# Query norms, denominators and the expansion of their reciprocals on 32-wide groups of the TensorE array

**Profiler page.** One profiled execution on the slowest core, in us unless ns is written; L12 is line 12 of the kernel. 1 busy time (PEld: TensorE's weight loads), 2 busy tenths in 40 slices (PEclk: granted clock), 3 DMA queues, 4 the chain that ended last, 5 costly groups with the idle time before them and its releaser, 6 DMA issues.

```text
span 795.4 us, 9697 instructions; the slowest of 8 cores (787.3 to 795.4 us)
## 1 busy us (share of the span) xinstructions
PE 757.2 (95%) x3785; PEld 346.0 (43%) x3856; DVE 266.4 (33%) x322; ACT 210.3 (26%) x277; POOL 23.5 (3%) x33
## 2 busy tenths in 40 slices
PE   3889999989988999999999999999999999999997
PEld 1345454554433334444444444444444444444443
DVE  2455444234444588843310301302203103113013
ACT  1243434343544443333012021031030120220210
POOL 3000000000000000000000000000000000000000
PEclk9899999999989899999999999999999999999999
DMA  9996003085300033330005160033240042603013
GB/s 118 158 164 97 1 1 107 3 145 172 105 1 1 0 54 54 54 53 1 1 1 84 23 105 1 1 53 54 28 80 0 1 62 44 106 27 159 27 53 159
DMA packets 29179, 46.88 MB, mean 59 GB/s; under 512 B 1472, under 2 KB 15808, under 8 KB 29136
## 3 DMA queue, kind: packets, MB, share of 16 engines
q0 software_dynamic: 22240, 29.46, 24.0%
q1 hardware_dynamic: 6896, 16.80, 6.0%
HBM read 67.33 MB, written 8.39 MB: 95 GB/s over the span
## 4 chain that ended last, share of the span: by engine, by line
PE 91%; DMA 4%; ACT 2%; issue 1%; DVE 1%; POOL 1%; ACTq 0%; DVEq 0%; POOLq 0%
PE PA L165 30%; PE PB L165 22%; PE PD L165 19%; PE PC L165 16%; DMA wv_bf<-wqkvT 4%; PE PB L341 1%; PE PC L304 1%; ACT v_c L523 1%; PE PC L251 1%; DVE M_bf L757 0%; PE PB L315 0%; ACT rE L567 0%; ACT q_c L547 0%; POOL wk_bf L944 0%; POOL xst L944 0%
## 5 line engine op out<-in xcount | busy, mean ns | idle before, releaser
L165 PE MATMUL PC<-wq_bf,qt_sb 128*128 128x512 bf16 x502 | 115.2, 379 | 0.5
L165 PE MATMUL PA<-u,qt_sb 128*128 128x512 bf16 x501 | 115.0, 379 | 0.6
L165 PE MATMUL PB<-u,qt_sb 128*128 128x512 bf16 x503 | 114.9, 379 | 0.5
L165 PE MATMUL PD<-wq_bf,qt_sb 128*128 128x512 bf16 x502 | 114.9, 379 | 0.5
L671 ACT ACTIVATE wq_bf<-PB,b_sb 128x1024 bf16<-128x1024 f32 x32 | 35.6, 1113 | 265.9 <-PE PB L165 265.9
L931 DVE TENSOR_TENSOR x_sb<-x_sb,PC 128x1024 f32<-128x1024 f32 x24 | 29.3, 1222 | 200.1 <-PE PC L165 200.1
L165 PEld LDWEIGHTS PC<-wq_bf,qt_sb 128*128 128x128 bf16 x512 | 50.2, 98 | 60.3
L165 PEld LDWEIGHTS PD<-wq_bf,qt_sb 128*128 128x128 bf16 x512 | 50.2, 98 | 60.3
L165 PEld LDWEIGHTS PA<-u,qt_sb 128*128 128x128 bf16 x512 | 50.0, 98 | 60.5
L165 PEld LDWEIGHTS PB<-u,qt_sb 128*128 128x128 bf16 x512 | 50.0, 98 | 60.5
L165 PE MATMUL PB<-wv_bf,u 128*128 128x512 bf16 x247 | 56.7, 379 | 8.8 <-ACT v_c L523 5.9
(11 more groups left out here) (97 smaller groups left out, 529.2 us busy)
## 6 DMA issues: line engine op xcount, KB each, us to landing
qt_sb<-w POOLq DMA_DIRECT2D x16, 1024.0 KB, 8.7
x_sb<-xT SPq DMA_DIRECT2D x4, 2048.0 KB, 11.0
outT<-ostg SPq DMA_DIRECT2D x16, 512.0 KB, 2.6
xst<-xT POOLq DMA_DIRECT2D x3, 1024.0 KB, 28.2
wk_bf<-wqkvT POOLq DMA_DIRECT2D x2, 1024.0 KB, 19.5
wv_bf<-wqkvT POOLq DMA_DIRECT2D x1, 2048.0 KB, 34.7
wq_bf<-wqkvT POOLq DMA_DIRECT2D x1, 2048.0 KB, 39.6
woutT_bf<-woutT POOLq DMA_DIRECT2D x1, 2048.0 KB, 17.5
```

The source lines that it names most:

```text
L165: return t.matmul(out, lhsT, rhs, start=k == 0, stop=k == n - 1)
```

**Old kernel.**

- time, median of 3 runs: 797.81 us (794.28 to 922.83)
- the profiled execution's own time: 797.43 us
- its span on the slowest core (core 0): 795.4 us
- spans of the eight cores: 787.3 to 795.4 us
- mean granted TensorE clock: 0.987 (core 0) to 0.996
- busy: TensorE matmul, weight load: 757.2 us (95%), 346.0 us (43%)
- busy: VectorE, ScalarE, GpSimd: 266.4, 210.3, 23.5 us
- chain that ended last: TensorE 91%, DMA 4% (the value weights), ScalarE 2%

**Reference program.**

```python
def _feature_map(x, rf):
    proj = jnp.einsum('bhnd,fd->bhnf', x, rf) / jnp.sqrt(jnp.float32(NUM_FEATURES))
    norm = jnp.linalg.norm(x, axis=-1, keepdims=True)
    return jnp.exp(proj - norm)
...
q_prime = _feature_map(q, random_features)        # 16 heads of 64
k_prime = _feature_map(k, random_features)
kv = jnp.einsum('bhnf,bhnd->bhfd', k_prime, v)
normalizer = jnp.einsum('bhnf,bhf->bhn', q_prime, k_prime.sum(axis=2))
out = jnp.einsum('bhnf,bhfd->bhnd', q_prime, kv)
out = out / (normalizer[..., None] + 1e-06)
...
x = x + attention(layernorm(x))
x = x + relu(layernorm(x) @ W1 + b1) @ W2 + b2
```

**Modification.** The squared norms and the denominators get an array of 128 rows in place of 16. Piece j goes to output rows 32g to 32g + 31, with g = j mod 4, and only two matmuls (j and j + 4) add up in one group, where eight added up before. In its group piece j's two heads come out in rows of their own (pieces j and j + 4 share the group), each repeated eight times so that all 32 rows are filled. All that follows, the logarithm and exponentials on ScalarE, the addition and the reciprocals on VectorE and the copy to bf16, runs on 128 partitions in place of 16, with the same 512 elements on each. The expansion of piece p reads the 32 rows of its own group as 32 rows of the array, where it read all 16 rows before. A new constant array `obq` is loaded ahead of the random features; the expansion's constants grow from 16 x 1024 to 128 x 1024; the copies of the denominators' columns are four in place of two. In the list of semaphores `d_obq` is new, and the host passes `obq` along.

```diff
@@ -47,7 +47,8 @@
     obk = nc.dram_tensor("obk", [128, 128], F32, kind="ExternalInput").ap()
-    expf_h = nc.dram_tensor("expf", [16, 1024], F32, kind="ExternalInput").ap()
+    expf_h = nc.dram_tensor("expf", [128, 1024], F32, kind="ExternalInput").ap()
+    obq_h = nc.dram_tensor("obq", [128, 64], F32, kind="ExternalInput").ap()
     bout_h = nc.dram_tensor("bout", [128, 8], F32, kind="ExternalInput").ap()
@@ -75,22 +76,23 @@
         onec = sbuf("onec_bf", [128, 8], BF16)
-        expfb = sbuf("expf_bf", [16, 1024], BF16)
+        expfb = sbuf("expf_bf", [128, 1024], BF16)
+        obqb = sbuf("obq_bf", [128, 64], BF16)
         kvs = sbuf("KV_sb", [128, 1024], F32)
...
         ssb = sbuf("s_sb", [128, 8], F32)
-        scols = sbuf("s_cols", [128, 144], BF16)
+        scols = sbuf("s_cols", [128, 256], BF16)
         nrmk = sbuf("nrmk", [128, 64], F32)
...
         msq = sbuf("msq", [128, C1], F32)
-        nq = sbuf("nq", [16, C1], F32)
-        rE = [sbuf(f"rE{i}", [16, C1], F32) for i in range(2)]
-        rD = sbuf("rD", [16, C1], F32)
-        rR = sbuf("rR", [16, C1], F32)
-        rRb = [sbuf(f"rRb{i}", [16, C1], BF16) for i in range(2)]
+        nq = sbuf("nq", [128, C1], F32)
+        rE = [sbuf(f"rE{i}", [128, C1], F32) for i in range(2)]
+        rD = sbuf("rD", [128, C1], F32)
+        rR = sbuf("rR", [128, C1], F32)
+        rRb = [sbuf(f"rRb{i}", [128, C1], BF16) for i in range(2)]
@@ -290,8 +292,12 @@
                     t.wait_ge(S["act_e1"], c)
+                else:
+                    t.wait_ge(S["d_obq"], 16)
+
                 for j in range(8):
-                    i = mm(D0[0:16, :], obkb[:, 16 * j:16 * (j + 1)], blk(sqb, j), j, 8)
+                    a, g = divmod(j, 4)
+                    i = mm(D0[32 * g:32 * g + 32, :], obqb[:, 32 * a:32 * a + 32], blk(sqb, j), a, 2)
                 i.then_inc(S["pe_nq"], 1)
@@ -318,13 +324,15 @@
                 if c == 0:
-                    t.wait_ge(S["act_sc"], 2)
+                    t.wait_ge(S["act_sc"], 4)
                     t.wait_ge(S["dve_ssb"], NC1)
...
                 for p in range(8):
-                    i = mm(D1[0:16, :], scols[:, 16 * p:16 * (p + 1)], piece(qt, c, p), p, 8)
+                    a, g = divmod(p, 4)
+                    i = mm(D1[32 * g:32 * g + 32, :], scols[:, 32 * p:32 * (p + 1)],
+                           piece(qt, c, p), a, 2)
                 i.then_inc(S["pe_den"], 1)
@@ -338,8 +346,9 @@
                     t.wait_ge(S["dve_m"], 8)
-                t.matmul(EXP[p % 2], expfb[:, p * 128:(p + 1) * 128], rRb[c % 2][:], start=True,
-                         stop=True).then_inc(S["pe_ex"], 1)
+                rows = slice(32 * (p % 4), 32 * (p % 4) + 32)
+                t.matmul(EXP[p % 2], expfb[rows, p * 128:(p + 1) * 128], rRb[c % 2][rows, :],
+                         start=True, stop=True).then_inc(S["pe_ex"], 1)
@@ -555,17 +564,17 @@
                     s.wait_ge(S["pe_nq"], c + 1)
-                    s.activation(out=nq[:], in_=D0[0:16, :], func=AF.Ln).then_inc(S["act_e1"], 1)
+                    s.activation(out=nq[:], in_=D0, func=AF.Ln).then_inc(S["act_e1"], 1)
                 elif step == 1:
...
                     s.activation(out=nq[:], in_=nq[:], func=AF.Exp,
-                                 scale=cst[0:16, 4:5]).then_inc(S["act_e2"], 1)
+                                 scale=cst[:, 4:5]).then_inc(S["act_e2"], 1)
                 else:
...
                     s.activation(out=rE[c % 2][:], in_=nq[:], func=AF.Exp,
-                                 bias=cst[0:16, 3:4]).then_inc(S["act_e3"], 1)
+                                 bias=cst[:, 3:4]).then_inc(S["act_e3"], 1)
@@ -635,15 +644,18 @@
                         s.wait_ge(S["dve_zero"], 2)
-                        sc_v = scols.ap().rearrange("p (g c) -> p g c", c=18)
+                        sc_v = scols.ap().rearrange("p (k g n m a) -> p k g n m a", k=2, g=4, n=8,
+                                                    m=2)
                         kb = kvb.ap().rearrange("p (g c) -> p g c", c=128)
...
                                 S["act_kvb"], 1)
-                            s.copy(out=sc_v[rows, :, a:a + 1],
-                                   in_=ssb[rows, :, None]).then_inc(S["act_sc"], 1)
+                            for k in range(2):
+                                s.copy(out=sc_v[rows, k, :, :, k, a],
+                                       in_=ssb[rows, 4 * k:4 * k + 4, None].broadcast_to(
+                                           [64, 4, 8])).then_inc(S["act_sc"], 1)
                     if 1 <= sl <= 4 and 2 <= j <= 4:
@@ -761,7 +773,7 @@
                     v.wait_ge(S["dve_rec"], 2 * c)
-                v.tensor_add(rD[:], D1[0:16, :], rE[c % 2][:]).then_inc(S["dve_den"], 1)
+                v.tensor_add(rD[:], D1, rE[c % 2][:]).then_inc(S["dve_den"], 1)
@@ -949,6 +961,7 @@
             load(obkb[:], obk, "d_obk")
+            load(obqb[:], obq_h, "d_obq")
             load(rf2b[:], rf2, "d_rf")
@@ -1052,10 +1065,16 @@
         obk[64:128, 16 * p + 2 * p + 1] = 1.0
-    expf = np.zeros((16, 1024), np.float32)
+    expf = np.zeros((128, 1024), np.float32)
     for p in range(8):
-        expf[2 * p, p * 128:p * 128 + 64] = 1.0
-        expf[2 * p + 1, p * 128 + 64:(p + 1) * 128] = 1.0
+        r = 32 * (p % 4) + 2 * (p // 4)
+        expf[r, p * 128:p * 128 + 64] = 1.0
+        expf[r + 1, p * 128 + 64:(p + 1) * 128] = 1.0
+    obq = np.zeros((2, 64, 2, 8, 2, 2), np.float32)
+    for a in range(2):
+        for k in range(2):
+            obq[a, :, k, :, k, a] = 1.0
+    obq = np.ascontiguousarray(obq.reshape(128, 64))
     bout_h = np.ascontiguousarray(b_out.reshape(8, 128).T)
```

More of the change, by code:

```diff
@@ L34 @@
             "dve_x2", "dve_l2q", "dve_l2m", "dve_l2v", "dve_l2s", "dve_u2", "dve_acc", "dve_o")
-DMA_SEMS = ("d_bias", "d_x0a", "d_x0b", "d_wka", "d_wkb", "d_obk", "d_rf", "d_wv", "d_x1", "d_x2",
+DMA_SEMS = ("d_bias", "d_x0a", "d_x0b", "d_wka", "d_wkb", "d_obk", "d_obq", "d_rf", "d_wv", "d_x1", "d_x2",
             "d_x3", "d_expf", "d_wq", "d_wo", "d_xr0", "d_xr1", "d_xr2", "d_xr3", "d_w1a", "d_w1b",
@@ L1068 @@
             "wqkvT": wqkvT, "woutT": woutT, "w1": w1, "w2": w2,
-            "rf2": rf2, "obk": obk, "expf": expf,
+            "rf2": rf2, "obk": obk, "obq": obq, "expf": expf,
             "bout": bout_h, "b1": b1_h, "b2": b2_h,
```

**After the run.** Change in run time: -1.5%.

The changed kernel takes 784.62 us (median of 4 runs, 783.62 to 786.43), against 794.28 and 797.81 us for the kernel before; the ratio is 0.9849, 95% interval 0.9827 to 0.9871. In some executions the cores of one die run at a lower clock and the time is several per cent longer; these are left out of every time and ratio here. The profiled execution took 786.43 us, its longest span is 784.1 us (core 6).

The account below looks back on a forecast made before the run. Between about 190 and 325 us of the span the prediction took the chain to run mostly through TensorE. Savings of 8 + 3.5 - 1, about 10 us (1.3%), gave 787.5 us, between 780 and 796.

Parts of the forecast that it names:

- The calls: Eight norm and denominator calls on TensorE: from 1.73 us each to an estimated 0.75 us with column groups, 8 us saved.
- The expansions: Pairs of expansion matmuls on TensorE: from 0.53 to about 0.3 us side by side, 3.5 us saved over 16.
- The wait for the reciprocals: Ahead of a chunk's first expansion: 2.10 us, hanging on ScalarE's copy behind the query copies; moves with TensorE and stays.
- The copies ahead of the fold: Two more short copies standing ahead of the fold, perhaps 0.4 us lost.
- The loads at the start: One more small load issued ahead of the value weights, whose transfer lies on the chain; a like issue took 0.55 us.
- The way to the other side: On TensorE: groups don't overlap, each new group's 90 ns weight load stands bare, 64 loads add 5.8 us; kernel takes 803 us.

**Why the time came out as forecast, and which terms of the sum failed.**

Main cause: eight calls on TensorE, the squared norms and the denominators of four chunks, each took eight matmuls one after the other (1.73 us), and with four column groups, each with 32 output rows of its own, they take two steps (0.44 us), because four matmuls start together. All calls lie on the chain, and no engine behind them took the time back: the middle stretch of the kernel, from the first fold of the key-value state into the output weights to the last sum over the third chunk in the second layer norm, went from 139.6 to 127.2 us on cores at full clock. By the matmuls' starts, 10.3 of these 12.4 us are the calls. With the column groups undone alone, the middle stretch went back from 127.2 to 136.4 us and the time from 784.6 to 791.9 us (ratio 0.9849 to 0.9956).

- Forecast 787.5 us between 780 and 796; measured 784.62 us, ratio 0.9849 (0.9827 to 0.9871). About 12 us were gained where 10 were forecast.
- **The calls, mis-sized: the step that failed.** That the groups run side by side was right; the price of a call was not. The prediction put it at 0.75 us, for want of a row that shows groups side by side, and so 8 us for eight calls. The trace after shows 0.44 to 0.45 us to a call behind it, the two steps of 0.22 us that the prediction gave for groups fully side by side, and 0.54 us to a matmul of another shape. From the starts the eight calls went from 14.3 to 4.0 us, 10.3 us saved. The Trainium skill ("TensorE: Matmul & The Clock Gate", measured speedup vs the span model) gives 2.38 for three column groups; here four give 1.73 / 0.44 = 3.9.
- **The expansions, right in step and counted too often.** A pair was forecast to go from 0.53 to about 0.3 us by running side by side, 3.5 us for 16 pairs. On core 1 ten of the 16 pairs went to 0.32 us; all 16 together went from 8.5 to 6.3 us, and 2.2 us were saved. The pairs that come first behind the wait for the reciprocals took 0.49 to 0.52 us, where they took 0.52 us before; why they gain so little stays open. The third pair of slots 2 and 3 of the query loop takes 0.60 us on that core; the one in slot 2 starts at 230.06 us, and VectorE's scaling with the pair before it, whose PSUM it needs, runs until 230.21 (1.28 us from 228.93). No run took that wait away. Nor are the row groups (32 rows of the array for each matmul of a pair) the only way to the gain: a matmul behind one of another tile shape starts 0.1 us late, so a pair of 16 or of 32 rows pays 0.1 us ahead of it and 0.1 us behind it. With all 128 rows and no row groups a pair takes 0.43 us, but the round from pair to pair takes the same 2.37 us, and the middle stretch 127.0 us against 127.2. The step of 0.22 us that the row groups save pays for their changes of shape.
- **The wait for the reciprocals stays, right.** It was 2.10 us before and is 2.11 us after, in slots 2 and 3, because it hangs on the query copies that ScalarE makes first; the whole pattern moved ahead with TensorE.
- **The copies ahead of the fold, priced without a row.** The prediction took off 0.4 us for two more copies. ScalarE's copies of the denominators' columns went from two of 0.22 us to four of 0.26 us, and TensorE didn't wait for them: its waits in the fold, for VectorE, are 0.33 and 0.17 us, in the same places as before.
- **The loads at the start, right for the issue, with the low clock left out.** The prediction took 0.55 us for the issue of one load, and the issue took 0.54 us. It had no term for what followed. In the profile after, the first value matmul came 1.1 us later, and then TensorE worked at low clock at the values on all eight cores (one of eight before); the first fold came 3.3 us later (189.55 against 186.25 us, median of the cores). In a second execution of the same kernel it came at 187.45 us, with low clock on four; with both constants loaded behind the last chunk of x it came at 186.25 us again, with low clock on none. In all six profiled executions with the expansions' constants, now eight times as large, in their old place (the changed kernel twice and four variants of it) the fold came at 187.40 to 189.55 us with low clock on four to eight cores. That points to the loads as the cause; the times don't resolve it (782.23 us with both loads late, 783.64 us without), and what decides how much the start loses isn't settled: among all profiles there are cores that waited 3.2 us for the value weights and kept full clock, and others that waited 2.0 us and lost it. As an estimate: the span of the median core, averaged over 24 executions before and 8 after, went from 790.4 to 779.1 us, and 12.4 - 11.3 leaves about 1 us for the start.
- **The way to the other side, no overlap and weight loads bare,** did not come: all eight weight loads of a call are in flight within its first 0.16 us, and the next call starts 0.44 us after it. The Trainium skill ("TensorE: Matmul & The Clock Gate", "The mechanism") has a weight load pulled ahead of matmuls in flight when it goes to another row group or to a background weight buffer. Here all weight loads of a call use the same 128 rows and are in flight ahead all the same, so different row groups are not needed for it. By the same section matmuls start strictly in order. With the two matmuls of each column group put next to each other four matmuls still started together and the kernel took 783.75 us; which four these were the trace doesn't tell, so no run here shows whether that order was kept.

That the total came so close is in part luck. By these readings the sum is 10.3 + 2.2 - 1, about 11.5 us, where the prediction had 8 + 3.5 - 1: the calls saved 2.3 us more than forecast, the expansions 1.3 us less, and the 1 us taken off stood for an issue and copies, while it was the late and slow start that cost about as much.

The spans of the slowest cores in the two profiled executions show 11.3 us less (795.4 to 784.1), and they add up otherwise: the middle stretch of the slowest core went from 146.0 to 130.4 us, and 3.2 of these 15.6 us are less low clock on that core (6.4 us lost to it before, 3.2 after), while its fold came 4.3 us later. Taken at full clock, the middle stretch gained 12.4 us, 10.3 by the calls and 2.2 by the expansions, to within rounding. Undoing the column groups alone took back 9.2 us and not 10.3, because calls of the full 128 columns are spared the changes of the tile's shape.

**What to carry to other kernels.**

Where sums over few output columns stand on TensorE's chain, spread them over four groups of 32 output partitions: four matmuls here then cost one step of 0.22 us, in both orders that were run, and the elementwise work costs the other engines hardly more on 128 rows than on 16 (the logarithm of 512 columns 602 ns against 581, the addition 682 against 671). Thin shapes have a price of their own: each change of the tile's shape between neighbouring matmuls costs 0.1 us, so for a pair of matmuls with few rows, filling all 128 rows with zero weights was as fast as row groups (2.37 us from pair to pair in both). Constants that are wanted late can stand behind the loads on which the start waits: in the profiles the first fold came 1.2 us or more later where they did not, though the times don't resolve it.

**What the runs showed of the hardware that was not expected.**

- The order of matmuls of different column groups didn't matter: 0, 4, 1, 5, ... (783.75 us) ran as fast as 0, 1, 2, 3, 4, ... (784.62 us), with four in flight within the first 0.04 us of a call and the next four 0.22 us later.
- A matmul behind one of another tile shape starts 0.1 us late: a query group of eight takes 1.82 us to a call of 16 or 32 columns or to an expansion of 16 or 32 rows, and 1.72 to 1.73 us to one of the full shape.
- The same wait can cost the clock or not: behind waits of 2.0 to 4.4 us for the value weights the granted clock fell to half, and the first 16 value matmuls took 5.0 to 6.5 us in place of 3.6, on some cores of one execution and not on others with a wait as long. In one execution of the changed kernel a core that waited 2.28 us took 5.17 us for them, and another that waited 3.13 us took 3.61 us.
